# Counting kept neighbours half a tile at a time, from within the first norm

## What was changed

TensorE's counting and VectorE's comparison are called for one half of a tile in place of a whole tile. On TensorE seven half counts come between the norm's turned tiles and eight between the last four feature tiles, ahead of the transpose of the scores. On VectorE seven comparisons stand within the norm's steps 19 to 26, and eight more ahead of the score tables. ScalarE's first mask of head 0 stands ahead of the weights of heads 0 and 1, which come after the masks k = 0 and 2 (head 2's after k = 5). The degree's counts are copied half by VectorE and half by ScalarE.

```diff
-            def count_tensor(t):
-                for pair in range(2):
...
+            def count_tensor(t, pair):
...
                     feature_tensor(2 * q - 3)
-            count_tensor(0)
-            for t in range(T - 4, T):
+                if q == 2:
+                    count_tensor(0, 0)
+                    count_tensor(0, 1)
+                if q >= 3:
+                    count_tensor((q - 1) // 2, (q - 1) % 2)
+            for n, t in enumerate(range(T - 4, T)):
                 feature_tensor(t)
+                for i in range(7 + 2 * n, 9 + 2 * n):
+                    count_tensor(i // 2, i % 2)
             pe.wait_ge(feat_out, 2 * T)
             t_.transpose(PS[:, 6, 0:P], sv[:, 0:H, :].rearrange("p h t -> p (h t)"), ident_f[:, :])\
                 .then_inc(srow_mm, 1)
-            for t in range(1, T + 1):
-                count_tensor(t)
+            for i in range(15, 2 * T + 2):
+                count_tensor(i // 2, i % 2)
...
-            weights_high(0)
-            weights_high(1)
             for h in range(H):
...
-                    if h == 0 and k == 5:
-                        for pair in range(2):
-                            act.wait_ge(degb_mm, pair + 1)
-                            a_.activation(degb[:, pair * HALF:(pair + 1) * HALF].rearrange("p (b n) -> p b n", b=2),
-                                          PS[:, 2 * pair:2 * pair + 2, :], ACT.Copy).then_inc(degb_cp, 1)
-                    if k == 3 and h == 0:
-                        weights_high(2)
+                    if h == 0 and k == 7:
+                        act.wait_ge(degb_mm, 2)
+                        a_.activation(degb[:, HALF:N].rearrange("p (b n) -> p b n", b=2), PS[:, 2:4, :], ACT.Copy)\
+                            .then_inc(degb_cp, 1)
+                    if k in (0, 2, 5) and h == 0:
+                        weights_high((0, 2, 5).index(k))
...
-            def keep(t):
-                for pair in range(2):
...
+            def keep(i):
+
+                t, pair = i // 2, i % 2
...
+            KEEP_AT = {19: 0, 20: 1, 21: 2, 23: 3, 24: 4, 25: 5, 26: 6}
...
-            for t in range(5):
-                keep(t)
+                if i in KEEP_AT:
+                    keep(KEEP_AT[i])
+
+            for i in range(7, 15):
+                keep(i)
             sync(feat_out, 2 * T)
...
-            keep(5)
+            keep(15)
+            keep(16)
...
-            keep(6)
+            keep(17)
+            keep(18)
...
-            keep(7)
+            keep(19)
+            keep(20)
...
             weights_low(0)
-            for t in range(8, 11):
-                keep(t)
+            for i in range(21, 28):
+                keep(i)
             weights_low(1)
-            for t in range(11, T):
-                keep(t)
+            for i in range(28, 2 * T):
+                keep(i)
+            sync(degb_mm, 1)
+            v.tensor_copy(degb[:, 0:HALF].rearrange("p (b n) -> p b n", b=2), PS[:, 0:2, :]).then_inc(degb_cp, 1)
```

More of the change, by code:

```diff
@@ L636, in feature_tensor @@
                 rows_tensor(PS[:, 6 + t % 2, 0:DC], HT0, W0, t, DC, (ones[:, :], brow)).then_inc(feat, 1)
-            def count_tensor(t):
-                for pair in range(2):
[L640 to L648, removed]
-                    for c in (2 * pair, 2 * pair + 1):
-                        mm = t_.matmul(PS[:, c, :], upto[:, :], AT[:, t, c * CH:(c + 1) * CH], start=(t == 0),
-                                       stop=False, skip_group_check=True)
-                    mm.then_inc(cum_mm, 1)
+            def count_tensor(t, pair):
+                if t >= 1:
+                    pe.wait_ge(kept, 2 * (t - 1) + pair + 1)
+                    for c in (2 * pair, 2 * pair + 1):
+                        mm = t_.matmul(PS[:, c, :], after[:, :], AT[:, t - 1, c * CH:(c + 1) * CH], start=False,
+                                       stop=(t == T), skip_group_check=True)
+                if t == T:
+                    mm.then_inc(degb_mm, 1)
+                    return
+                pe.wait_ge(at_in[t // 2], 32)
+                for c in (2 * pair, 2 * pair + 1):
+                    mm = t_.matmul(PS[:, c, :], upto[:, :], AT[:, t, c * CH:(c + 1) * CH], start=(t == 0),
+                                   stop=False, skip_group_check=True)
+                mm.then_inc(cum_mm, 1)
             pe.wait_ge(consts, 5)
@@ L1234, in fold_low_0 @@
                 split_low(brow[32:33, D:DC], PS[0:1, 7, 4 * H:6 * H], PR, brow[0:1, D:DC]).then_inc(brow_lo, 1)
-            def keep(t):
-                for pair in range(2):
[L1238 to L1241, removed]
+            def keep(i):
+                t, pair = i // 2, i % 2
+                sync(cum_mm, i + 1)
+                v.tensor_scalar(KT[:, t, pair * HALF:(pair + 1) * HALF].rearrange("p (b n) -> p b n", b=2),
+                                PS[:, 2 * pair:2 * pair + 2, :], CAP + OWN - 0.5, None, ALU.is_le, saturate=False)\
+                    .then_inc(kept, 1)
+            KEEP_AT = {19: 0, 20: 1, 21: 2, 23: 3, 24: 4, 25: 5, 26: 6}
             for i in range(LN_STEPS):
```

## The computation

```python
h = jnp.maximum(_layernorm(x), 0.0)
# layer 0: attention with 8 heads of 32 features
h = (x @ W_w.T + W_b).reshape(Bn, H, D)
s_src = jnp.einsum('bhd,d->bh', h, a_src); s_dst = jnp.einsum('bhd,d->bh', h, a_dst)
e = leaky_relu(s_src[:, None, :] + s_dst[None, :, :], 0.2)
e = jnp.where(adj[:, :, None] == 0, -1e9, e)
attn = softmax(e, axis=1)
out = elu(jnp.einsum('ijh,jhd->ihd', attn, h))
# layer 2: only the first 64 neighbours of a row are kept
keep = Ab & (jnp.cumsum(Ab, axis=1) <= 64)
# layers 1 and 2 divide by the number of neighbours, deg or cnt
```

## Baseline

| | before |
|---|---|
| time, median of 3 runs | 1081.82 us |
| profiled execution: its time, its span | 1079.22 us, 1077.5 us |
| TensorE (PE) busy | 1009.5 us, 94% |
| VectorE (DVE) busy | 718.0 us, 67% |
| ScalarE (ACT) busy | 504.9 us, 47% |
| VectorE busy from 20 to 40 us | 9.02 of 20 us |
| VectorE busy from 40 to 60 us | 16.89 of 20 us |
| VectorE busy from 60 to 90 us | 29.18 of 30 us |
| TensorE busy from 60 to 90 us | 22.28 of 30 us |

### Its profile

The page is one execution under the profiler, slowest core; times in us unless marked ns, Lnnn a source line. Parts: engine busy times, 40 slices in busy tenths (PEclk is TensorE's granted clock), DMA queues, the critical chain, the costliest instruction groups (busy, mean ns, idle before and its releaser), DMA issues.

```text
span 1077.5 us, 17396 instructions
## 1 busy us (share of the span) xinstructions
PE 1009.5 (94%) x7221; PEld 588.5 (55%) x7221; DVE 718.0 (67%) x1202; ACT 504.9 (47%) x699; POOL 31.0 (3%) x52
## 2 busy tenths in 40 slices
PE   3879999999899999999999999999999999999988
PEld 2527989999754654754444444344443444344435
DVE  5598999999988551553568546853578247833685
ACT  5558799999561251461234224332344124422334
POOL 4021100000000000000000000000000000000000
PEclk9999999999999999999999999999999999999999
DMA  9910112221130040051003300340014100322002
GB/s 153 115 68 2 42 41 80 87 74 61 50 69 10 2 79 1 1 105 52 1 10 72 56 1 10 45 83 1 1 30 83 25 1 14 75 50 79 1 1 78
DMA packets 106888, 48.66 MB, mean 45 GB/s; under 512 B 90037, under 2 KB 103738, under 8 KB 105786
## 3 DMA queue, kind: packets, MB, share of 16 engines
q1 hardware_dynamic: 103738, 43.36, 16.9%
q0 software_dynamic: 2304, 4.20, 4.0%
q10 hardware_dynamic: 768, 0.00, 0.0%
HBM read 34.88 MB, written 4.26 MB: 36 GB/s over the span
## 4 chain that ended last, share of the span: by engine, by line
PE 72%; DVE 12%; ACT 2%; issue 2%; DVEq 0%
PE ps L797 16%; PE ps L554 15%; PE ps L785 14%; PE ps L789 14%; PE ps L602 5%; PE ps L710 4%; DVE arena L1369 3%; DVE arena L1356 2%; PE ps L686 1%; DVE arena L1299 1%; PE ps L735 1%; DVE arena L1628 1%; PE ps L606 1%; DVE ps L1583 1%; ACT arena L1210 0%
## 5 line engine op out<-in xcount | busy, mean ns | idle before, releaser
L797 PE MATMUL ps<-arena 128*128 128x512 fp8e4 x896 | 195.3, 379 | 4.8 <-DVE ps L1553 4.8
L785 PE MATMUL ps<-arena 128*128 128x512 f16 x720 | 178.8, 385 | 10.6 <-ACT arena L1129 10.6
L1018 ACT ACTIVATE arena<-arena 128x2048 fp8e4<-128x2048 f32 x96 | 183.4, 1988 | 2.1 <-PE ps L710 2.1
L789 PE MATMUL ps<-arena 128*128 128x512 f16 x720 | 175.6, 380 | 0.0
L554 PE MATMUL ps<-arena 128*128 128x512 fp8e4 x768 | 166.2, 379 | 0.0
L797 PEld LDWEIGHTS ps<-arena 128*128 128x128 f16 x896 | 87.3, 98 | 111.5 <-issue 6.8
L710 PE MATMUL ps<-arena 128*128 128x132 f16 x2048 | 126.5, 222 | 6.5 <-DVE arena L1299 6.4
L1583 DVE SCALAR_TENSOR_TENSOR ps<-degb,vcol,ps 128x512 f32<-128x512 f16 x120 | 88.5, 752 | 62.8 <-PE ps L789 62.8
L710 PEld LDWEIGHTS ps<-arena 128*128 128x128 fp8e4 x2048 | 120.9, 98 | 8.4 <-DVE arena L1299 5.9
L785 PEld LDWEIGHTS ps<-arena 128*128 128x128 f16 x720 | 70.8, 99 | 98.4 <-issue 15.9
L554 PEld LDWEIGHTS ps<-arena 128*128 128x128 f16 x768 | 75.2, 98 | 90.0
(11 more groups left out here) (157 smaller groups left out, 992.1 us busy)
## 6 DMA issues: line engine op xcount, KB each, us to landing
arena<-source_scores SPq DMA_DIRECT2D x8, 1024.0 KB, 4.8
arena<-in_adj_t POOLq DMA_DIRECT2D x16, 256.0 KB, 20.4
arena<-arena SPq DMA_TRANSPOSE x160, 2.5
arena<-in_x SPq DMA_DIRECT2D x2, 1024.0 KB, 7.3
residual<-arena SPq DMA_DIRECT2D x1, 2048.0 KB, 7.7
arena<-residual SPq DMA_DIRECT2D x1, 2048.0 KB, 9.1
out<-arena SPq DMA_DIRECT2D x8, 256.0 KB, 2.1
arena<-in_l_r_t SPq DMA_DIRECT2D x3, 256.0 KB, 6.5
```

The costliest lines, as they stand in the source:

```text
L785: t_.matmul(PS[:, bank, :], WQG[gate][:, a, k, o], QT[:, b, k, c * CH:(c + 1) * CH], start=(k == 0 and a == b == 0), stop=False)
L789: mm = t_.matmul(PS[:, bank, :], WSG[gate][:, a, k, o], state[:, b, k, cols], start=False, stop=(k == K - 1 and a == 1))
L797: mm = t_.matmul(PS[:, bank, :], left(i, s), right(i), start=(first and i == i0 and s == 0), stop=(i == i1 - 1 and s == 1), skip_group_che ...
L1018: a_.activation(MS[:, n % NM, :], SBC[h % 2], ACT.Relu, scale=BIG, bias=BIGS[:, h, t:t + 1], saturate=False).then_inc(y_act, 1)
```

## Measured

The edit hardly moved the run time (-0.42%).

The changed kernel took 1076.06 us (median of seven runs, 1073.91 to 1078.15) against 1080.22 us of the kernel before over seven runs in the same comparison: a ratio of 0.9958, 95% interval 0.9946 to 0.9971. In us that is 4.5 less (1080.22 x 0.0042), with an interval of 3.1 to 5.8. The forecast of 1080.1 us had the direction right, and the time lies within its range; it gave the change 1.7 us.

The account below looks back on a forecast made before the run. VectorE's half-tile comparisons were taken to set the end before the head loop; seven moved early (8.3 us), but scores eight later made VectorE wait 4 to 5 us, leaving 1.7 us: 1080.1 us, range 1075.5 to 1084.

Parts of the forecast that it names:

- TensorE paces the end of the norm: Norm's last stretch: becomes TensorE's through the counting matmuls; last turned tile at 39 to 40 us instead of 37.
- The 10.1 us that the prediction names behind the turned tile: TensorE after the last turned tile: four features with eight half counts take 10.1 us, ahead of the scores' transpose.
- VectorE reaches head 0's weights with 21 comparisons done at 63.5 us: Ahead of the head loop: VectorE, with 21 half comparisons done, arrives at head 0's weights at 63.5 us.
- all 32 comparisons of the kernel before run from 45.3 us on: Kernel before: VectorE runs 32 half-tile comparisons of 1.18 us each, one behind another from 45.3 us.
- The store of the scores takes 7.0 us: Behind the transpose at about 52 us: copy, 7.0 us store, 5.6 us broadcast load; scores at 64.5 to 65.5 us.
- the prediction's own sum: Head loop start: weights' point near 69.1 us instead of 70.8, 1.7 us left, so the loop at about 85.4 us.
- The wait that hung on that step: At head 0's weights, expected at about 68 us: VectorE arrives at 63.5 us and waits 4 to 5 us.
- the gain behind it: Behind VectorE's wait of 4 to 5 us: 1.7 us left as gain at the head loop.
- All that the head loop gains goes on to the end: From head loop to kernel end: head 0 is TensorE's, so the 1.7 us earlier start goes on to the end.
- The split copy costs VectorE 1.2 us and saves ScalarE as much: Counts' copy ahead of the head loop: split over two engines, it costs VectorE 1.2 us and saves ScalarE as much.

## Review

### Why the prediction was right in direction and too small in size

**The main cause.** Half comparisons moved into time in which VectorE stood idle. With 15 instead of ten of them done at 54 us, the last ends at 78.63 us and not at 84.89, and the head loop starts at 80.91 us and not at 87.09. The early half counts alone, with ScalarE's list as before, took 2.8 us off (1.5 to 4.0); ScalarE's new order and the split copy alone took nothing off and added 1.5 us (0.4 to 2.7); all together took 4.5 us off (3.1 to 5.8). So the early half counts are the cause, and ScalarE's list decides how much of them shows.

**TensorE paces the end of the norm: right.** The prediction had the last turned tile at 39 to 40 us and the transpose of the scores at about 52, because seven and then eight half counts stand ahead of it. The trace of the changed kernel has 39.46 and 52.72. The 10.1 us that the prediction names behind the turned tile come to about 50 us only; two more feature tiles and the seventh half count, together 2.5 us, stand between.

**VectorE reaches head 0's weights with 21 comparisons done at 63.5 us: right.** It was 63.39 us. That all 32 comparisons of the kernel before run from 45.3 us on is a slip: two had run at 39.88 us. No term of the sum hangs on it.

**The store of the scores takes 7.0 us: this step failed.** The prediction took that length from the trace of the kernel before and put it behind the later transpose: scores at 64.5 to 65.5 us, the weights at 68, a wait of 4 to 5 us for VectorE. But 7.0 us was the length of that store amid the adjacency's loads. Issued at 53.33 us, when those were ending, it took 1.7 us; in the kernel before with only the transpose moved later, the store went from 7.0 to 1.6 us. The first mask began at 59.68 us, 4.6 us after the issue of its load where the prediction had 5.6, and VectorE did not wait at all. Without the wait of 4 to 5 us the prediction's own sum puts the head loop at 80.4 to 81.4 us in place of 85.4; it started at 80.91. The Trainium skill, in "DMA: Bandwidth & Descriptors", section "Queues, rings and completion order", says that each DMA engine takes turns between the queues that have work for it; the 7.0 us beside the stream and the 1.6 us without it agree with that.

**The wait that hung on that step was right, the gain behind it was not.** With the changed kernel's loads of the scores held back to 60.14 us, about where a store of 7.0 us would have put them, VectorE waited 4.36 us and the kernel took 1081.44 us, no faster than before (ratio 1.0009, 0.9998 to 1.0020). The prediction would have given it 1.7 us. Of the difference 1.3 us were lost ahead of the head loop, since TensorE's counting matmuls ran at half speed after its wait of 5.71 us (1.04 us a pair against 0.59) and VectorE waited for them, and 1.3 us in the loop's first 32 matmuls (3.33 us against 2.00). The prediction had no term for TensorE's clock.

**All that the head loop gains goes on to the end: this step failed in part.** Of 6.18 us at its start, 1.05 were given back at once: TensorE's first base sum waited 0.89 us for the degree, which VectorE copies out behind its fifth cut mask, and VectorE began those masks only after its own copy of the counts. Where the second layer's sums begin, 4.38 us were left. The prediction had 1.7 us at the loop and at the end, with no term for that wait.

**The split copy costs VectorE 1.2 us and saves ScalarE as much: right.** Its net came out as nothing that can be measured: with both copies on ScalarE the kernel took 1074.91 us, ratio 0.9944 (0.9927 to 0.9962), against 0.9958 (0.9946 to 0.9971). In the traces what VectorE spends on its copy comes back as a later degree, 84.05 us against 83.06.

**What stays open.** Once the counts are early, the order of masks and weights, the later copies, or both are worth something: with masks first and the copies on ScalarE behind the eighth mask, the time went from 2.8 us to 6.0 us under the kernel before. How much of that is the order and how much the later copies was not separated, and the traces show only part of it: 1.4 us by the loop's third group (88.75 against 87.34 us) and 1.9 where the second layer's sums begin (301.62 against 299.69 us).

### What to carry to other kernels

A DMA's length read from a trace belongs to the traffic around it: before it is added behind a moved step, look at what else is in flight at the new time. When work moves into an engine's idle time, follow the engine that feeds it as well; here TensorE's list, and not VectorE's, set how much of the idle time could be filled and when the next input left. A gain in one list shows only as far as the lists beside it let it through, so follow each input of the next stage to its own end.

### What the runs showed of the hardware

The same 64 KB store took 7.0 us beside a stream of about 105 GB/s and 1.6 to 1.7 us as that stream ended.

A VectorE subtraction took 1.96 us in place of 1.25 when a GpSimd product had begun 0.22 us ahead of it.

TensorE's clock fell to half, which is 1.2 of 2.4 GHz, behind waits of 1.98, 2.10, 2.75 and 5.71 us. Behind 2.10 and 2.75 us the groups of 32 matmuls took 2.5 to 3.7 us in place of 2.0 to 2.1, and behind 1.98 and 5.71 us the pairs of counting matmuls took 1.02 to 1.06 us in place of 0.59. The length of the wait ahead does not tell it alone: with the transpose moved later TensorE waited 1.12 us ahead of the head loop, just as before, and the loop's first 32 matmuls took 3.49 us (clock 0.50 from 88 to 90 us), where before they took 2.00. With the loads of the scores held back it was 1.12 us and 3.33 us as well.
